# Graph network kernel: the compare of source one-hots with its node numbers in PSUM

**Trace summary.** One profiled execution on the slowest core, in us unless ns is written; L12 is line 12 of the kernel. 1 busy time (PEld: TensorE's weight loads), 2 busy tenths in 40 slices (PEclk: granted clock), 3 DMA queues, 4 the chain that ended last, 5 costly groups with the idle time before them and its releaser, 6 DMA issues. The chain is left out here.

```text
span 8204.1 us, 96536 instructions
## 1 busy us (share of the span) xinstructions
PE 4466.8 (54%) x27562; PEld 3368.7 (41%) x27562; DVE 3884.1 (47%) x5429; ACT 1605.5 (20%) x2960; POOL 6273.6 (76%) x5477
## 2 busy tenths in 40 slices
PE   2444445665666656621112566666566666666665
PEld 2334334555565555411111344444344444344443
DVE  6555555666646666512212444444444443444444
ACT  0000002333323333300000111121111111111111
POOL 6888886777767777567777788888788887788887
PEclk8667665666656666755555677777677777677776
DMA  7555555777757777622222344443444443444443
GB/s 153 135 134 132 131 129 109 147 147 148 145 116 145 147 146 148 136 72 58 59 58 57 86 96 94 96 95 88 93 95 97 95 95 87 93 96 95 96 96 77
DMA packets 2168031, 886.49 MB, mean 108 GB/s; under 512 B 1794743, under 2 KB 2044260, under 8 KB 2161108
## 3 DMA queue, kind: packets, MB, share of 16 engines
q1 hardware_dynamic: 1083012, 446.95, 23.8%
q10 hardware_dynamic: 909808, 252.48, 13.5%
q0 software_dynamic: 174688, 180.89, 12.0%
HBM read 610.50 MB, written 269.09 MB: 107 GB/s over the span
## 5 line engine op out<-in xcount | busy, mean ns | idle before, releaser
L1183 POOL DMA_INDIRECT edges_a<-src_table,idx x3643 | 4546.7, 1248 | 1265.9 <-issue 1098.8
L1190 POOL DMA_INDIRECT edges_a<-src_table,idx x1616 | 1526.5, 945 | 535.9 <-issue 458.3
L1737 DVE TENSOR_TENSOR early<-src_b,node_id 128x3200 fp8e4<-128x3200 f32 x397 | 1376.7, 3468 | 10.3 <-DMA src_b<-src_rows 10.3
L1757 DVE TENSOR_TENSOR_SCAN st<-pen,st,ps 128x512 f32<-128x512 bf16 x300 | 383.9, 1280 | 1948.2 <-PE ps L1542 1948.2
L1465 PE MATMUL ps<-ident,edges_a 128*128 128x128 f32 x1212 | 482.0, 398 | 1162.2 <-DMA edges_a<-src_table,idx 1161.9
L1455 PE MATMUL ps<-ident,edges_a 128*128 128x128 f32 x808 | 212.2, 414 | 1485.5 <-DVE edges_a L1778 833.9
L1465 PEld LDWEIGHTS ps<-ident,edges_a 128*128 128x128 f32 x1212 | 195.5, 161 | 1430.7 <-DMA edges_a<-src_table,idx 1201.5
L1455 PEld LDWEIGHTS ps<-ident,edges_a 128*128 128x128 f32 x808 | 136.1, 206 | 1550.5 <-DVE edges_a L1778 875.5
L1550 PEld LDWEIGHTS ps<-ident,st 128*128 128x128 f32 (+1 forms) x3636 | 603.0, 190 | 258.6 <-issue 248.1
L1550 PE MATMUL ps<-ident,st 128*128 128x128 f32 (+1 forms) x3636 | 704.9, 334 | 6.1 <-DVE st L1757 6.1
L1468 PE MATMUL ps<-dst_b,win_sb 128*64 128x128 f32 x4848 | 689.5, 374 | 0.0
(11 more groups left out here) (228 smaller groups left out, 5155.7 us busy)
## 6 DMA issues: line engine op xcount, KB each, us to landing
states_sum<-hb ACTq DMA_DIRECT2D x505, 256.0 KB, 3.0
edges_a<-src_table,idx POOLq DMA_INDIRECT x5259
win_sb<-dst_table SPq DMA_DIRECT2D x1616, 48.5 KB
states_att<-hb ACTq DMA_DIRECT2D x202, 388.0 KB
dst_b<-in_dst_row SPq DMA_DIRECT2D x50, 1024.0 KB, 12.0
sel<-onehots SPq DMA_DIRECT2D x305, 128.0 KB, 4.9
win_sb<-dst_table ACTq DMA_DIRECT2D x1212, 32.0 KB
win_sb<-dst_table SPq DMA_DIRECT2D x1212, 32.0 KB
```

Source lines behind the costliest of these rows:

```text
L1183: pool.indirect_dma_start(rows[:, u, j * D:(j + 1) * D], None, srcs[q.r], bass.IndirectOffsetOnAxis(ap=idx[:, h, at:at + 1], axis=0))\
L1190: pool.indirect_dma_start(xe_a[:, s, j * KA:j * KA + D], None, srcs[q.r], bass.IndirectOffsetOnAxis(ap=idx_a[:, s, j:j + 1], axis=0))\
L1737: nc.vector.tensor_tensor(onehot_b[:, i % 2, :, :], src_b[:, h, o:o + P].unsqueeze(1).to_broadcast([P, NB, P]), node_id[:, :].unsqueeze(2) ...
L1757: nc.vector.tensor_tensor_scan(st[0:w, s % V, :], d0, d1, init, op0, op1).then_inc(q.st_ready.sem, 1)
```

**Old kernel.**

| | before |
|---|---|
| median of 3 runs | 8224.27 us (8218.69 to 8224.7) |
| profiled execution, its span | 8205.95 us, 8204.1 us |
| busy POOL / PE / DVE / ACT | 6273.6 / 4466.8 / 3884.1 / 1605.5 us |
| gathers of sum, relation and max rounds (L1183, POOL) | 3643, least 938, median 944, most 4268 ns |
| gathers of the attention rounds (L1190, POOL) | 1616, least 940, median 944, most 1123 ns |
| one-hot compare (L1737, DVE) | 397, mean 3468 ns |
| placing (L1747, DVE) in 7000 to 7400 us | 35, mean 350 ns |

**Computes.**

```python
x = _layernorm(x + _L0_gnn_ref(x, edge_index))          # degree-normalized sum of x[src] by dst
x = _layernorm(x + _L1_gnn_ref(x, edge_index, ...))     # two attention convolutions, a skip product
x = _layernorm(x + _L2_gnn_ref(x, weight, ...))         # (x @ W[rel])[src] * w, summed by dst
x = _layernorm(x + _L3_gnn_ref(x, edge_index, ...))     # three rounds of:
#   h = relu([x[dst], x[src] - x[dst]] @ W1 + b1) @ W2 + b2
#   x = relu(segment_max(h, dst))
```

**Patch.** The node numbers are copied once into PSUM bank 5 before the sum round and once before the first max round, and the compare reads them there. The products of a step go to bank 4, so that the place of a step's products is the same in each step; the pick waits until the step before has been placed. (A step has one pick, so `m` is 1 throughout.) A row of last nodes used in the setup moves from banks 4 and 5 to 6 and 7.

```diff
+        ids_ps = ps[:, 5, 0:NB]
+        pick_ps = ps[:, 4, 0:2 * PARTS * D]
-        last_ids = ps[0:1, 4:6, :].rearrange("p b f -> p (b f)")
+        last_ids = ps[0:1, 6:8, :].rearrange("p b f -> p (b f)")
...
                 def pick(c, s, n):
-                    for i in range(q.before(c), q.before(c + 1)):
-                        wait(pe, (q.onehot_made, i + 1), (q.placed, i - 1))
-                        if i == 0:
-                            pe.wait_ge(table_split, q.tables_split)
+                    if not q.picks[c]:
+                        return
+                    if c == q.first_pick:
+                        pe.wait_ge(table_split, q.tables_split)
+                    wait(pe, (q.placed, q.picks_up_to(c - 1)))
+                    for k_, i in enumerate(range(q.before(c), q.before(c + 1))):
+                        wait(pe, (q.onehot_made, i + 1))
+                        at = (1 - k_) * PARTS * D
                         for b in range(NB):
-                            last = nc.tensor.matmul(ps[:, 4 + i % 2, 0:PARTS * D], onehot_b[:, i % 2, b, :],
+                            last = nc.tensor.matmul(pick_ps[:, at:at + PARTS * D], onehot_b[:, i % 2, b, :],
                                                     tables[q.r][:, b, :, :].rearrange("p k f -> p (k f)"),
                                                     start=b == 0, stop=b == NB - 1)
-                        last.then_inc(q.picked.sem, 1)
+                    last.then_inc(q.picked.sem, 1)
...
                         nc.vector.tensor_tensor(onehot_b[:, i % 2, :, :],
                                                 src_b[:, h, o:o + P].unsqueeze(1).to_broadcast([P, NB, P]),
-                                                node_id[:, :].unsqueeze(2).to_broadcast([P, NB, P]), ALU.is_equal,
+                                                ids_ps.unsqueeze(2).to_broadcast([P, NB, P]), ALU.is_equal,
                                                 saturate=False).then_inc(q.onehot_made.sem, 1)
...
                 def place_rows(c, s, n):
-                    for k_, i in enumerate(range(q.before(c), q.before(c + 1))):
-                        j = 2 * TC - 1 - k_
-                        wait(dve, (q.picked, i + 1), (q.turned, c - U + 1))
-                        nc.vector.reduce_sum(rows[:, c % U, j * D:(j + 1) * D],
-                                             ps[:, 4 + i % 2, 0:PARTS * D].rearrange("p (k f) -> p f k", k=PARTS),
-                                             axis=AX.X).then_inc(q.placed.sem, 1)
+                    m = q.picks[c]
+                    if not m:
+                        return
+                    wait(dve, (q.picked, q.picks_up_to(c)), (q.turned, c - U + 1))
+                    nc.vector.reduce_sum(rows[:, c % U, (2 * TC - m) * D:2 * TC * D].rearrange("p (m f) -> p m f", m=m),
+                                         pick_ps[:, (2 - m) * PARTS * D:2 * PARTS * D]
+                                         .rearrange("p (m k f) -> p m f k", m=m, k=PARTS),
+                                         axis=AX.X).then_inc(q.placed.sem, 1)
...
+                if k in PICKS and (q.r == 0 or ROUNDS[q.r - 1] not in PICKS):
+                    nc.vector.tensor_copy(ids_ps, node_id[:, :]).then_inc(ids_copied, 1)
+                    dve.wait_ge(ids_copied, ...)
```

More of the change, by code:

```diff
@@ L272, in gnn_kernel @@
         table_split = sem("table_split")
+        ids_copied = sem("ids_copied")
         LN1, LN2 = ["sum", "mean", "centred", "square", "var"], ["rstd", "norm"]
@@ L388, in __init__ @@
                 if kind in PICKS:
-                    picks, self.span = sum(self.picks), PB // self.most
+                    picks, self.span = sum(p > 0 for p in self.picks), PB // self.most
                     self.src_loaded = [shared(f"src_loaded_{h}", 16 * len(range(self.first_pick + h * self.span, C_,
                                                                                 2 * self.span))) for h in range(2)]
-                    self.onehot_made = shared("onehot_made", picks)
+                    self.onehot_made = shared("onehot_made", sum(self.picks))
                     self.picked = shared("picked", picks)
@@ L414, in before, with step_of, picks_up_to @@
                 return sum(self.picks[0:max(c, 0)])
+            def step_of(self, i):
+                return next((c for c in range(self.first_pick, self.steps) if self.before(c + 1) > i), 0) if i >= 0 else -1
+            def picks_up_to(self, c):
+                return max(c - self.first_pick + 1, 0)
         rounds = [Round(r, k) for r, k in enumerate(ROUNDS)]
@@ L1434, in pick @@
                 def pick(c, s, n):
-                    for i in range(q.before(c), q.before(c + 1)):
-                        wait(pe, (q.onehot_made, i + 1), (q.placed, i - 1))
-                        if i == 0:
-                            pe.wait_ge(table_split, q.tables_split)
+                    if not q.picks[c]:
[6 more added lines that the diff above has]
+                        at = (1 - k_) * PARTS * D
                         for b in range(NB):
-                            last = nc.tensor.matmul(ps[:, 4 + i % 2, 0:PARTS * D], onehot_b[:, i % 2, b, :],
+                            last = nc.tensor.matmul(pick_ps[:, at:at + PARTS * D], onehot_b[:, i % 2, b, :],
                                                     tables[q.r][:, b, :, :].rearrange("p k f -> p (k f)"),
                                                     start=b == 0, stop=b == NB - 1)
-                        last.then_inc(q.picked.sem, 1)
+                    last.then_inc(q.picked.sem, 1)
                 def placed(c):
-                    return [(q.placed, q.before(c + 1))] if q.picks[c] else []
+                    return [(q.placed, q.picks_up_to(c))] if q.picks[c] else []
                 def turn(c, s, n):
@@ L1735, in make_onehot @@
                         h, use, o = at % 2, at // 2, (of * q.most + k_) * P
-                        wait(dve, (q.src_loaded[h], 16 * (use + 1)), (q.picked, i - 1))
+                        wait(dve, (q.src_loaded[h], 16 * (use + 1)), (q.picked, q.picks_up_to(q.step_of(i - 2))))
                         nc.vector.tensor_tensor(onehot_b[:, i % 2, :, :],
                                                 src_b[:, h, o:o + P].unsqueeze(1).to_broadcast([P, NB, P]),
-                                                node_id[:, :].unsqueeze(2).to_broadcast([P, NB, P]), ALU.is_equal,
+                                                ids_ps.unsqueeze(2).to_broadcast([P, NB, P]), ALU.is_equal,
                                                 saturate=False).then_inc(q.onehot_made.sem, 1)
                 def place_rows(c, s, n):
-                    for k_, i in enumerate(range(q.before(c), q.before(c + 1))):
-                        j = 2 * TC - 1 - k_
-                        wait(dve, (q.picked, i + 1), (q.turned, c - U + 1))
-                        nc.vector.reduce_sum(rows[:, c % U, j * D:(j + 1) * D],
-                                             ps[:, 4 + i % 2, 0:PARTS * D].rearrange("p (k f) -> p f k", k=PARTS),
-                                             axis=AX.X).then_inc(q.placed.sem, 1)
+                    m = q.picks[c]
[6 more added lines that the diff above has]
+                                         axis=AX.X).then_inc(q.placed.sem, 1)
                 def scan(c, s, d0, d1, op0, op1):
@@ L1869, in _ @@
                     dve.wait_ge(ones_set, 2)
+                if k in PICKS and (q.r == 0 or ROUNDS[q.r - 1] not in PICKS):
+                    nc.vector.tensor_copy(ids_ps, node_id[:, :]).then_inc(ids_copied, 1)
+                    dve.wait_ge(ids_copied, sum(ROUNDS[p] in PICKS and (p == 0 or ROUNDS[p - 1] not in PICKS)
+                                                for p in range(q.r + 1)))
                 if k == ATT:
```

**Forecast.** GpSimd's row gathers were taken to pace the sum and max rounds: 8224 us less 1108 us of stalls gives 7116, plus 30 us for unevenness makes 7146 us, 8 times in 10 between 7095 and 7290.

**Effect.** The edit saved 13.3% of the run time.

| | before | after |
|---|---|---|
| median of 4 runs | 8221.48 us (8216.63 to 8224.7) | 7128.28 us (7121.69 to 7133.73) |
| ratio | | 0.867, 95% interval 0.8655 to 0.8685 |
| profiled span | 8204.1 us | 7119.9 us |
| gathers of sum, relation and max rounds, busy | 4546.7 us | 3456.8 us |
| one-hot compare, mean | 3468 ns | 3462 ns |

The kernel is 13.3% faster. A step's length is worked out from the windows, as the stretch times seven divided by the number of gathers in it.

The account below looks back on a forecast made before the run.

Parts of the forecast that it names:

- That GpSimd paced the rounds where the change acts: Sum and max rounds: GpSimd issues seven gathers a step, one after another, 0.30 us between them, and never idles.
- That a compare with both tensor sources in SBUF stalls a gather, and one with a source in PSUM doesn't: Sum and max rounds: a gather meeting the compare takes 3.98 us, a free one 0.94 us; a PSUM source ends this.
- The price, 2.8 us for each compare and 1108 us in all: Gathers: 4546.7 us would become 3439 us, so 1108 us are stalls, 2.8 us for each of 397 compares, all on the path.
- The 30 us given back: Shortened steps: some unevenness among PE, DVE and DMA takes back 30 us of the gain.
- That PE, DVE and DMA would fit into 8.7 us: Shortened step: PE needs about 7.6 us (max), DVE 5.1 (max) and 6.5 (sum); DMA share about 0.69 (sum).
- That the single bank for PE's products, and PE's wait for the placing of the step before, would be mostly hidden: Sum and max steps: a pick waits for the previous placing by DVE, under 0.4 us, mostly hidden.
- The other side, about 8330 us,: Rival: DVE's long compare itself stalls gathers, reading PSUM lengthens it, the added wait shows in 397 steps; slower given 0.02.

**Why the prediction was right.**

**That GpSimd paced the rounds where the change acts: right.** It issued gathers with 0.30 us between them, and what each lost went straight to the end: the gathers' busy time fell by 1089.9 us and the span by 1084.2 us.

**That a compare with both tensor sources in SBUF stalls a gather, and one with a source in PSUM doesn't: right, and this is the cause of the gain.** Before, exactly 397 gathers lasted over 2.5 us, one for each compare, and each ended 0.81 to 0.83 us behind that compare; after, none over 1.2 us. With the node numbers read from SBUF again and all else of the change kept, the kernel took 8214.04 us, no different from before; with the two sources of the changed compare exchanged, 7124.73 us; with the compare of the kernel before made of 25 operations against a scalar, all in SBUF and together half as long again, 7168.49 us. So the second tensor source in SBUF is the cause, not DVE's long work and not its reading of SBUF. In all of these the node numbers are the one source that was moved; that it is the pair of sources, whichever tensors they are, is shown only in small, by products of two other SBUF tensors in the relation round (last section). The prediction had for this step one stalled gather, and one unhindered beneath a scan, and called it an assumption.
**The price, 2.8 us for each compare and 1108 us in all: right.** The time fell by 1093 us, 2.75 us for each of the 397. Putting the SBUF source back in the sum round alone cost 263 us, 2.71 us for each of its 97.

**The 30 us given back: not found.** The prediction took off 1108 us of stalls and added 30 us for the unevenness of shorter steps. In the traces 1089.9 us of gather time and 1084.2 us of span went, so at most 6 us were given back; by the medians it is nothing. The stalls that the change could remove were in turn put 18 us too high: the sum took all 3643 gathers down to 944 ns, but the 808 of the relation round, where there is no compare, averaged 961 ns before and after the change (776.6 and 776.5 us), which is 14 of the 18 us, and those of the other rounds came down to 945 ns. That the forecast of 7146 us lies only 18 us from the measured 7128.28 us is in part luck: the two errors have opposite signs, and with the second alone it would have been 12 us too low.

**That PE, DVE and DMA would fit into 8.7 us: right.** Steps take 8.8 us in the sum round and 8.7 us in the max rounds. The DMA share rose to 0.69 in the sum round, as forecast, with the gathers at their undisturbed length. (DVE's need in a max step is 5.0 us by the window before, 173.67 us in 400 at 11.6 us a step, and not the 5.1 us of the prediction; nothing hangs on it.)

**That the single bank for PE's products, and PE's wait for the placing of the step before, would be mostly hidden: right, for one tile a step.** Alone they changed the time by a ratio of 0.9998 (0.9987 to 1.0008). With two one-hot tiles in every max step they closed a loop of compare, placing and product, 13.5 us a step, and the kernel took 8443.74 us; a signal for each product brought that to 7410.55 us.

**The other side, about 8330 us,** for whose 106 us over the time before the prediction gave no working, rested on the compare's length as such being what stalls GpSimd, and on a longer compare from PSUM. The compare takes 3462 ns from PSUM and 3468 ns from SBUF, and under the longer compare by scalars no gather lost more than 0.25 us (the longest took 1197 ns).

**What to carry to other kernels.**

Look for gathers, or other GpSimd work, whose longest instance is several times the median, and for the DVE operation that runs through each long one. If that operation takes two tensors from SBUF, put a small constant one in PSUM, make it a scalar for each partition, or cut the operation up: here that took 13.3, 12.7 and 9.6% off the time. And price work that is to relieve an engine by what it does to that engine: before this change the one-hot tiles cost GpSimd 2.8 us each to spare it 1.25 us, and leaving them out would have been 587 us faster.

**What the hardware showed that was not expected.**

A stalled gather ends 0.81 to 0.83 us after the DVE operation does, in all 397 cases of the kernel before. One that is under way when the operation begins keeps its length: 247 gathers were, one of them by only 2 ns, and none took over 0.96 us. So what is held up is something at the gather's beginning. In the kernel before, in the last max round, a gather that began 0.23 us ahead of a compare and ran beside it for 0.71 us took 0.94 us (the compare's row holds two, merged; the second gather met the first of them):

```profile
7000.12 0.94 POOL L1183 DMA_INDIRECT edges_a<-src_table,idx  x1 [0.30 <-issue]
7000.35 6.89 DVE L1737 TENSOR_TENSOR early<-src_b,node_id 128x3200 fp8e4<-128x3200 f32 x2 [3.42 <-DMA src_b<-src_rows]
...
7001.37 3.29 POOL L1183 DMA_INDIRECT edges_a<-src_table,idx  x1 [0.30 <-issue]
```

In the relation round the two-source products of 128x256, 0.42 us each, can be seen to do the same in small: a gather that started 0.11 us after the first of two began took 1.13 us. It ended 0.82 us behind the first product, which ended at 3709.74 us; the second ran to 3710.08 us and did not hold it. In that round 76 gathers that began under such a product lasted over 1.0 us, each to 0.81 to 0.82 us behind the product's end. Here are the rows of that one in the kernel before, and those of one that was under way:

```profile
3709.31 0.76 DVE L1778 TENSOR_TENSOR edges_a<-edges_a,wgt_sb 128x256 f32<-128x256 f32 x2 [6.50 <-DMA edges_a<-src_table,idx]
3709.43 1.13 POOL L1183 DMA_INDIRECT edges_a<-src_table,idx  x1 [0.30 <-issue]
...
3719.60 0.94 POOL L1183 DMA_INDIRECT edges_a<-src_table,idx  x1 [0.30 <-issue]
3720.09 0.76 DVE L1778 TENSOR_TENSOR edges_a<-edges_a,wgt_sb 128x256 f32<-128x256 f32 x2 [7.47 <-DMA edges_a<-src_table,idx]
```

The later gather began 0.49 us ahead of the products, ran beside them for 0.45 us, and lost nothing.

Between two-source operations that follow each other closely a waiting gather mostly gets in, but not always: with the compare in five parts, in 12 of the 397 compares a gather waited through to the end of the last part. All 12 lie in the sum round, which has 97 of the compares. Why those did was not found.

PE's granted clock was higher where PE was busy for a larger share of the time: 0.74 of full speed in the last max round before, with PE busy 65% of the time, 0.85 after, with 82%, and 0.63 to 0.67 in the max rounds of the kernel without one-hot tiles, with 57% to 61%. Full speed is the level of 2.4 GHz, half of it that of 1.2 GHz, so after the change the max round spent more of its time at the upper level. In the kernel before, the 25 products of a step took 2.23 us at the upper level (at 7030.69 us) and 3.99 us where the lower one held until the last 0.3 us (at 7023.44 us). PE's busy time in a max step fell with it from 7.6 to 7.1 us.
